# Two semaphores instead of one for the loads of the normalised FFN input

## The edit

The four loads of a group take the names qNI0 and qNI1 in turn, where all had qNI. The list of what the second dequantisation waits for names both. The tile, the bytes, the order of issue and every wait of the matmuls on the four loads stay as they are.

```diff
@@ in emit_group, for j in range(gs)
                            wait=(p.wr(f"fxn2{gi}") if j == 0 else []) +
-                                [w1toks[-1], w2toks[-1]], q="qNI")
+                                [w1toks[-1], w2toks[-1]],
+                           q=f"qNI{j % 2}")
@@ after pass A
     passA = [("sT", p.cnt["sT"]), ("sS", p.cnt["sS"]), ("sV", p.cnt["sV"]),
-             ("qZO", p.cnt["qZO"]), ("qNI", p.cnt["qNI"])]
+             ("qZO", p.cnt["qZO"])] + \
+        [(q_, p.cnt[q_]) for q_ in ("qNI0", "qNI1") if q_ in p.cnt]
```

## The computation

```python
# x: (8, 2048, 1024)
x = x + layernorm(attn(layernorm(x), ...))      # gated linear recurrence, 16 heads of 64
def ffn(x):                                     # H = 1024, F = 4096, groups of 128
    h = layernorm(x) * ln_gamma + ln_beta
    w1 = dequant(fc1_q, fc1_scales)             # (q - 128) * scale, int32 -> float
    y = silu(h @ w1 + fc1_bias)
    w2 = dequant(fc2_q, fc2_scales)
    return x + 0.5 * (y @ w2 + fc2_bias)
x = x + layernorm(ffn(layernorm(x)))
```

## Where the time went without the edit

| | before |
|---|---|
| time, median of 2 runs | 2714.33 us (2705.22 to 2723.44) |
| the profiled execution's own time | 2729.42 us |
| its span, slowest core (core 3) | 2727.9 us |
| spans of the 8 cores | 2684.0 to 2727.9 us |
| TensorE matmul (PE) busy | 1273.0 us, 47% of the span |
| VectorE, ScalarE, GpSimd busy | 672.0, 448.3, 527.6 us |
| DMA fxn<-xn_d in the chain that ended last, from 1740 us on | 11.2% of that stretch |

### Profiler output for the unedited kernel

The page is one execution under the profiler, slowest core; times in us unless marked ns, Lnnn a source line. Parts: engine busy times, 40 slices in busy tenths (PEclk is TensorE's granted clock), DMA queues, the critical chain, the costliest instruction groups (busy, mean ns, idle before and its releaser), DMA issues.

```text
span 2727.9 us, 21707 instructions; the slowest of 8 cores (2684.0 to 2727.9 us)
## 1 busy us (share of the span) xinstructions
PE 1273.0 (47%) x7168; PEld 555.8 (20%) x7168; DVE 672.0 (25%) x1308; ACT 448.3 (16%) x1005; POOL 527.6 (19%) x441
## 2 busy tenths in 40 slices
PE   2606434533354434543454430197768018383664
PEld 2302112211222112211221110032223003131221
DVE  2322222222222322222222225400000441221303
ACT  0002222221222212221222210011001001111111
POOL 0001132112222132113222224000000402313223
PEclk9957667775666657665676565598889559696876
DMA  4160000000000000000000006500110651202121
GB/s 128 60 187 16 20 20 8 12 20 20 20 0 20 20 20 8 12 20 20 20 1 20 20 17 210 176 24 24 46 47 28 208 177 66 77 31 77 45 63 62
DMA packets 71650, 141.11 MB, mean 52 GB/s; under 512 B 38026, under 2 KB 38426, under 8 KB 69474
## 3 DMA queue, kind: packets, MB, share of 16 engines
q1 hardware_dynamic: 71156, 139.19, 15.9%
q0 software_dynamic: 384, 0.54, 0.1%
HBM read 110.73 MB, written 29.52 MB: 51 GB/s over the span
## 4 chain that ended last, share of the span: by engine, by line
PE 41%; DMA 16%; DVE 14%; POOL 10%; issue 9%; ACT 8%; SPq 1%; DVEq 1%; ACTq 0%; POOLq 0%
PE pp L329 22%; PE outp L329 9%; DMA fxn<-xn_d 4%; DMA xbuf<-x 2%; DMA sbc<-s1b_d 2%; PE pp L336 2%; DMA sbc<-s2b_d 2%; ACT Eb L689 2%; PE pp L773 2%; PE outp L813 1%; POOL scr L958 1%; PE pp L678 1%; POOL scr L954 1%; POOL fo L1368 1%; POOL scr L1028 1%
## 5 line engine op out<-in xcount | busy, mean ns | idle before, releaser
L329 PE MATMUL pp<-fxn,fw 128*128 128x512 bf16 x1024 | 272.3, 414 | 214.4 <-DMA fxn<-xn_d 214.4
L329 PE MATMUL outp<-fw,fh 128*128 128x512 bf16 x1024 | 237.8, 389 | 44.3 <-DVE ft L1292 18.6
L329 PEld LDWEIGHTS pp<-fxn,fw 128*128 128x128 bf16 x1024 | 95.4, 103 | 355.4 <-issue 299.5
L1252 ACT ACTIVATE fh<-pp 128x512 bf16<-128x512 f32 x128 | 76.4, 597 | 538.2 <-PE pp L336 538.2
L1046 PE MATMUL pp<-idn,xn2b 128*128 128x128 bf16 x128 | 16.2, 308 | 301.1 <-POOL xn2b L1033 301.1
L1116 POOL TENSOR_TENSOR scr<-sbc,g2col 128x1024 f32<-128x1024 bf16 x32 | 65.0, 2051 | 424.4 <-DMA sbc<-s1b_d 418.2
L721 POOL TENSOR_TENSOR khtm<-ktm,Ekh 128x1024 bf16<-128x1024 bf16 x16 | 33.8, 2114 | 562.3 <-ACT Ekh L713 527.7
L329 PEld LDWEIGHTS outp<-fw,fh 128*128 128x128 bf16 x1024 | 98.5, 99 | 175.1 <-issue 79.6
L329 PE MATMUL pp<-fw,bg2col_b 128*1 128x512 bf16 x64 | 23.1, 541 | 236.0 <-DVE fw L1123 146.5
L565 PE MATMUL pp<-idn,xn_tm 128*128 128x128 bf16 x128 | 16.2, 306 | 209.3 <-POOL xn_tm L557 209.3
L1278 DVE COPY ft<-outp 128x1024 f32<-128x1024 f32 x16 | 19.6, 1224 | 336.5 <-PE outp L329 336.5
(11 more groups left out here) (181 smaller groups left out, 2141.0 us busy)
## 6 DMA issues: line engine op xcount, KB each, us to landing
qst<-q SPq DMA_DIRECT2D x16, 1024.0 KB, 6.3
qst<-q SPq DMA_DIRECT2D x32, 512.0 KB, 5.1
xbuf<-x SPq DMA_DIRECT2D x16, 512.0 KB, 3.7
xmid_d<-xmidb SPq DMA_DIRECT2D x16, 512.0 KB, 2.6
sbc<-s1b_d SPq DMA_DIRECT2D x16, 512.0 KB, 7.5
sbc<-s2b_d SPq DMA_DIRECT2D x32, 256.0 KB, 4.7
fxn<-xn_d SPq DMA_DIRECT2D x32, 256.0 KB, 3.3
z2a_d<-ft SPq DMA_DIRECT2D x16, 512.0 KB, 2.6
```

The source lines that it names most:

```text
L329: e.matmul(o, a, b, start=f, stop=s, skip_group_check=True),
L1252: e.activation(out=fh[:, 512 * n:512 * n + G_], in_=ps_[:, 0:G_], func=AF.Silu),
```

## Forecast, written ahead of the run

The prediction took the four-load chain at the head of each of 8 FFN groups to set the end. Saving 8 x 5.5 = 44 us takes 2714 to 2670 us, 8 times in 10 between 2653 and 2692.

## On the chip

Faster: a run takes 1.1% less time than it did.

| | before | after |
|---|---|---|
| median of all runs | 2707.33 us (10 runs) | 2672.74 us (11 runs) |
| lowest | 2701.84 us | 2667.29 us |
| ratio after to before, 95% interval | | 0.9885 [0.9846, 0.9925] |
| the profiled execution's own time | 2729.42 us | 2702.91 us |
| TensorE's wait for the fxn loads, mean of the 8 cores | 212.2 us | 176.8 us |

The kernel is faster by 1.15%, 31 us (20 to 42 us); the median went from 2707 to 2673 us. The profiled execution of after (slowest core 5) is one of its longer ones, so stretches are compared here and not the two spans.

What follows compares the result with a forecast made beforehand.

Steps and rivals of the forecast that it cites:

- TensorE waits for nothing but these loads at the head of a group, and the whole chain is on the path: Head of each of 8 FFN groups: TensorE idles 214.4 us in 8 waits, all ended by the normalised-input load.
- The prediction's wider sentence: In the whole FFN, where the change acts, TensorE was said to wait for nothing but data.
- passes A and B give the same: The second pass's chain, 15.5 us at DMA share 0.49, is also on the path; 5.5 us saved in all 8 groups.
- Two loads in flight overlap, but not freely: In a group's load chain, two loads in flight push the DMA engines' busy share from 0.44 towards 0.8.
- all 6.2 us of engine time: DMA engines' busy time in the 14.1 us chain, taken as about 1.55 us per load, made of small packets.
- The chain would be about 8.5 us: Each group's chain, first load issue to matmul, falls from 14.1 us to about 8.5 us, saving 5.5 us.
- the sum of free overlap: A group's chain if paired loads did not slow each other: 2 x 3.4 + 0.6 = 7.4 us, 6.7 less.
- 1.1 us was allowed: Per group's chain, the allowance for busy DMA engines, between 7.4 us with free overlap and the 8.5 us taken.
- TensorE's clock pays nothing back: TensorE's clock stands at about half during the wait either way, and its slow restart stays, so no gain is lost.
- The counter-case of 2732 us: Paired loads take as long as in turn; clock some 6% lower behind each wait costs 18 us; no separate chance given.
- the starting point, 2714 us: Time of the whole kernel before the change, from which the predicted 44 us were taken.

## Review

### Why the prediction was nearly right

The forecast was 2670 us, no change beyond 2% but a gain; measured were 2672.74 us and 1.15%. **The main cause of the gain is that the four loads of each FFN group are no longer issued one behind the other: from the first issue to the first matmul a group took 14.33 us before and 9.87 us after, mean of 8 cores and 8 groups, which is 35.7 us over the eight groups, and the time fell by 31 us (20 to 42).** With the two semaphores in pass A alone, four chains were shorter and the kernel gained 20 us, about half; with four semaphores the chain fell to 8.16 us and the gain rose to 49 us. In all five changed kernels the gain agreed with eight times the shortening of the chain, within its interval.

**TensorE waits for nothing but these loads at the head of a group, and the whole chain is on the path.** Right. Its wait fell from 212.2 to 176.8 us (mean of the cores), 35.4 us, close to eight times the 4.46 us that the chain lost. The prediction's wider sentence, that TensorE waits for nothing but data in all of the FFN, is too strong: before the second product it also stands idle for 44.3 us, 18.6 us of them until VectorE's additions (ft, L1292) are done, and for 44.4 us after the change. That passes A and B give the same was right as well: their chains fell by 4.40 and 4.52 us.

**Two loads in flight overlap, but not freely, since the DMA engines are already busy 0.44 of the stretch.** Right in kind. The share rose to 0.73 in a stretch of pass A and 0.82 in one of pass B, the load's median from 3.3 to 4.0 us. But the prediction put all 6.2 us of engine time down to the four loads, 1.55 us each. That term was mis-read: about 1.5 us of it is a store of 512 KB of the group before, still in flight, and a load takes about 1.2 us, by a first group without a store (0.34 of 13.7 us for four). That small pieces are part of the cost was shown: the same bytes in rows of 2 KB took 2.7 us a load with one in flight, and with two in flight the second load was stretched by 0.7 us in place of 1.1. The store is the other part, as far as a comparison of groups can say: with 2 KB rows and two in flight the second load is stretched by 0.9 us where the store is in flight and by 0.3 us where there is none (means of 8 cores). The engine time in a stretch moved little, 6.2 us with one load in flight, 6.6 with two and 6.8 with four, where it filled 0.84 of it. That leaves little idle time to fill, and fits that four in flight gave only 1.7 us more a group.

On a load alone the Trainium skill, in its page "DMA: Bandwidth & Descriptors", section "Anatomy of one DMA — SWDGE (gpsimd) path", states about 2.0 us fixed and the bytes at 436 GB/s, by which 256 KB would be an estimated 2.6 us; by that rule, which is given for another issuing path, the 2.7 us of the load in 2 KB rows agree, and the 3.3 us of the load in 256-byte pieces do not. The Trainium skill's same page, section "Why small descriptors are slow (HBM only)", has 3 of the 11 cycles of a 256-byte piece, 27%, go to overhead. The trace agrees, by the DMA engines' own time: the four loads' pieces took them 4.6 us in 256-byte pieces and 3.4 to 3.5 us in 2 KB rows (second and third group of pass A, one in flight, mean of 8 cores), a quarter less. From issue to landing a load lost twice that, 0.6 us of 3.3 against 0.3 us of engine time; where the other 0.3 us went, no run shows.

**The chain would be about 8.5 us, 5.5 us less for each group, 44 us in all.** This is the step that failed in size: 9.87 us, 4.46 us less, 35.7 us. Two parts of it were too small. First, the sum of free overlap, 2 x 3.4 + 0.6 = 7.4 us, had the 0.6 us until the second issue but no term for the time from the last landing to the first matmul, 0.56 us in the median and 0.24 to 1.07 us over the 64 chains, before the change and after it alike. Second, 1.1 us was allowed for the loads being in each other's way. In the third group of pass A the parts are 0.62 us until the second issue, 4.38 us for that load, 0.07 us, 3.47 us for the fourth load and 0.56 us to the matmul, 9.1 us; the two loads take 7.85 us where 2 x 3.4 had been reckoned, 1.05 us more, so that allowance held there. With the tail in the sum the forecast would have been 9.1 us for the chain and, from 14.1 us, 40 us in all. Against these 9.1 us the mean chain was 9.53 us in pass A and 10.21 us in pass B, so the allowance was short by 0.4 and 1.1 us. Pass B's chains were longer before too, by 0.8 us, with 7.4 us of DMA engine time in them against 5.9 us in pass A.

**TensorE's clock pays nothing back.** Right. During the wait the granted clock is 0.54 on average before the change and 0.56 after it (8 cores, 8 groups), close to the lower of its two levels, 1.2 GHz; the first eight matmuls of a group take 3.6 us in both. In the 36 us behind each wait it is 0.93 in both, and the first product's mean matmul is 401 ns in both. The counter-case of 2732 us, in which a pair takes as long as two in turn and the clock falls by 6% in those 36 us, needed both; neither happened.

**The time.** 2670 against 2672.74 us is closer than the argument was. The gain was put 8 to 13 us too high, and the starting point, 2714 us from two runs, stood 7 us above the 2707 us of ten. The two errors partly cancel, and that is luck; the gain itself is what the reasoning can be judged by. Free overlap, 8 x 6.7 = 53.6 us, would have been 1.97%, just short of the 2% and not just at it.

### What to carry to other kernels

A run of loads that share one semaphore and gate on each other is a chain on the path wherever an engine waits for the last of them; read its length from the first issue to the first consumer, with the steps between loads and the tail behind the last landing, and multiply. How much overlap can still give is read from the DMA engines' busy share in that stretch rather than from the number of semaphores: at 0.44, two in flight took away 31% of the stretch, four 43%, and fewer, longer pieces together with two in flight 48% (four in flight with the longer pieces was not run). Ask whose bytes that share is: here a quarter of it belonged to a store issued 0.5 us before the loads. And look at what lies before the first issue: of the 212 us of wait, 97.6 us (about 1.2 us at the first group of each pass, 2.0 us at the other three of pass A and 29.75 us at the other three of pass B, 2 x 1.2 + 3 x 2.0 + 3 x 29.75) passed before any load was issued, in all groups but the first of a pass behind the stores of the group before; this change could not touch them, and issuing the loads ahead of those stores was not tried.

### What the hardware showed that was not expected

- The issue of a load took longer with more pieces and with more in flight: 320 ns in rows of 2 KB, 518 ns in 256-byte pieces, and with four such loads in flight 820 ns in the median and 2107 ns at most.
- Reading the moving operand as four runs of 128 columns, 1024 elements apart, cost no time: 379 ns in the median as with 512 columns in a row.
- With a store of 512 KB issued 0.5 us ahead of a chain, the first load took longer than without one, though each has its own semaphore: in 2 KB rows, one in flight, 3.2 to 3.3 us against 2.6 us at the head of a pass; in 256-byte pieces 3.7 against 3.3 us (pass A, means of 8 cores).
- A second load in flight in 2 KB rows was stretched by 0.9 us with that store in flight and by 0.3 us without it, both far from a full DMA share (0.63 and 0.50 in a stretch of each, core 1).
